# Scattering only the segment sums and projecting only the queries per edge tile, with reordered start and end of a one-core graph attention layer

**Trace summary.** One profiled execution on the slowest core, in us unless ns is written; L12 is line 12 of the kernel. 1 busy time (PEld: TensorE's weight loads), 2 busy tenths in 40 slices (PEclk: granted clock), 3 DMA queues, 4 the chain that ended last, 5 costly groups with the idle time before them and its releaser, 6 DMA issues.

```text
span 985.5 us, 17562 instructions
## 1 busy us (share of the span) xinstructions
PE 913.7 (93%) x6307; PEld 828.7 (84%) x6307; DVE 838.1 (85%) x1936; ACT 552.0 (56%) x1166; POOL 542.7 (55%) x508
## 2 busy tenths in 40 slices
PE   0499999999999999999999999999999999999941
PEld 0499999899899999999999999999999999999810
DVE  3598888989989899898898998989989989899741
ACT  1366656656566566565665655655656656666400
POOL 2654555665565565565565565566555656555131
PEclk9999999999999999999999999999999999999955
DMA  4355445455555555555555555655555655555221
GB/s 143 95 176 171 152 154 184 163 165 186 165 177 180 169 172 187 179 168 185 181 175 173 190 172 170 183 182 170 188 171 169 194 172 172 189 180 167 73 81 18
DMA packets 66997, 161.09 MB, mean 163 GB/s; under 512 B 13982, under 2 KB 29558, under 8 KB 66910
## 3 DMA queue, kind: packets, MB, share of 16 engines
q1 hardware_dynamic: 46502, 109.77, 33.5%
q0 software_dynamic: 18864, 48.88, 17.5%
q10 hardware_dynamic: 1544, 1.32, 0.4%
HBM read 98.04 MB, written 64.31 MB: 165 GB/s over the span
## 4 chain that ended last, share of the span: by engine, by line
PE 92%; DVE 2%; DMA 2%; issue 1%; POOL 1%; ACT 1%; SPq 0%; DVEq 0%; POOLq 0%; ACTq 0%
PE ps_y L1137 19%; PE ps_y L1142 9%; PE ps_qs L1152 9%; PE ps_kv L1152 9%; PE ps_hT L1125 9%; PE ps_sums L1184 5%; PE ps_qs L1157 5%; PE ps_y L1144 5%; PE ps_kv L1175 5%; PE ps_kv L1157 5%; PE ps_hT_edge L1097 4%; PE ps_kv L1178 2%; PE ps_qs L1162 2%; PE ps_e L1115 2%; PE ps_kv L1167 1%
## 5 line engine op out<-in xcount | busy, mean ns | idle before, releaser
L502 POOL TENSOR_TENSOR rstd<-var_eps,minus_half 128x6 f32<-128x6 f32 x98 | 133.3, 1360 | 261.6 <-DVE var_eps L865 261.6
L510 POOL DMA_INDIRECT x_edge<-in_x,tile_rows x196 | 202.1, 1031 | 76.7 <-issue 59.9
L627 ACT ACTIVATE normed<-x_in,shift,rstd 128x256 f32<-128x256 f32 x391 | 221.2, 591 | 0.0
L1137 PE MATMUL ps_y<-w_qs_high,hT_high 128*128 128x256 f32 (+1 forms) x782 | 218.5, 302 | 0.0
L1137 PE MATMUL ps_y<-w_qs_low,hT_high 128*128 128x256 f32 (+1 forms) x782 | 202.3, 281 | 0.0
L843 DVE TENSOR_TENSOR hT_low<-ps_hT,hT_high 128x512 fp32r<-128x512 f32 x196 | 134.2, 685 | 41.0 <-ACT hT_high L647 40.3
L880 DVE TENSOR_TENSOR x_in<-ps_y,x_in 128x512 f32<-128x512 f32 x196 | 134.4, 686 | 34.1 <-PE ps_y L1144 33.4
L1142 PE MATMUL ps_y<-w_qs_high,hT_low 128*128 128x256 f32 (+1 forms) x782 | 155.9, 281 | 0.0
L1137 PEld LDWEIGHTS ps_y<-w_qs_high,hT_high 128*128 128x128 f32 (+1 forms) x782 | 147.8, 189 | 0.0
L1137 PEld LDWEIGHTS ps_y<-w_qs_low,hT_high 128*128 128x128 f32 (+1 forms) x782 | 147.7, 189 | 0.0
L523 POOL DMA_INDIRECT out_rows<-final,tile_rows x98 | 102.6, 1047 | 53.5 <-issue 19.1
(11 more groups left out here) (152 smaller groups left out, 1928.4 us busy)
## 6 DMA issues: line engine op xcount, KB each, us to landing
x_in<-in_x SPq DMA_DIRECT2D x97, 512.0 KB, 6.2
out_rows<-x_in SPq DMA_DIRECT2D x97, 512.0 KB, 3.2
dst_row<-dst_table SPq DMA_DIRECT2D x98, 64.0 KB, 5.5
x_edge<-in_x,tile_rows POOLq DMA_INDIRECT x196, 3.3
e_in<-in_edge_attr,tile_rows POOLq DMA_INDIRECT x98, 6.2
out_rows<-final,tile_rows POOLq DMA_INDIRECT x98, 2.5
final<-dst_table SPq DMA_DIRECT2D x7, 56.0 KB
x_in<-in_x SPq DMA_DIRECT2D x1, 336.0 KB, 6.4
```

The costliest lines, as they stand in the source:

```text
L502: pool.tensor_tensor(rstd[n % AHEAD][:, :], var_eps[:, :], minus_half[:, :], ALU.pow)\
L510: pool.indirect_dma_start(out=to, out_offset=None, in_=table[:, :], in_offset=bass.IndirectOffsetOnAxis(ap=tile_rows[:, n, k:k + 1], axis= ...
L627: done = act.activation(normed[0:p, j, :], x_in[n % XR][0:p, j, :], ACT.Relu, scale=rstd[r][0:p, 2 + j:3 + j], bias=shift[r][0:p, 2 + j:3 ...
L1137: pe.matmul(at, hT[pair][:, k, c, 0:p], w_qs[part][:, c, D:2 * D], start=c == 0 and part == 0, stop=False)
```

**Timings so far.**

| what | us |
|---|---|
| time, median of 3 runs | 987.05 (986.74 to 988.0) |
| the profiled execution, its own time | 987.26 |
| span of the profiled execution | 985.5 |
| TensorE (PE) busy | 913.7 (93%) |
| VectorE (DVE) busy | 838.1 (85%) |
| ScalarE (ACT) busy | 552.0 (56%) |
| GpSimd (POOL) busy | 542.7 (55%) |
| first and last query-and-skip matmul | 39.1 and 928.9 |
| window 60 to 900: PE, DVE, ACT, POOL busy | 839.8, 761.7, 513.1, 492.3 |
| window 60 to 900: share of the DMA engines | 0.55 |
| load of the end rows near the end of the chain (963.43) | 6.20 |

**Task.**

```python
h = jnp.maximum(_layernorm(x), 0.0)
q, k, v = h @ Wq + bq, h @ Wk + bk, h @ Wv + bv      # (n, 8, 32)
e = edge_attr @ We
k_j = k[src] + e; v_j = v[src] + e; q_i = q[dst]
alpha = sum(q_i * k_j, axis=-1) / sqrt(32)
ex = exp(alpha - segment_max(alpha, dst)[dst])
alpha = ex / segment_sum(ex, dst)[dst]
out = segment_sum(v_j * alpha, dst) + h @ Ws + bs
return x + out
```

**Modification.** The indirect scatter adds to the stored node rows instead of writing over them. The edge tile therefore projects its destination rows with Wq alone (256 columns instead of 512), and `skip_and_x` is gone; the value bias less the key bias is added with the sums. The gather buffers go from four to three and are now released by the transposes of the edge attributes. The weights are loaded after the raw indices, in five transfers instead of ten; the first two rstd computations on GpSimd stand between the first gathers. In the last four steps two tiles are weighed per step (one in the last), and the seven tiles left after the steps use two buffers for the weighted values and two banks for the sums, each sum being added one tile later. Rows of the tiles' ends are loaded in two parts.

```diff
-    LAG = BEHIND + 1
     STORED = 2
 
+    HURRY = TILES - 4
+    WEIGHED = HURRY - BEHIND + 7
+
+    RR = 4
+
+    def weighed_in(n):
+        if n < HURRY:
+            return range(max(n - BEHIND, 0), max(n - BEHIND + 1, 0))
+        first = HURRY - BEHIND + 2 * (n - HURRY)
+        return range(first, min(first + 2, WEIGHED))
+
     AHEAD = 3
-    ER = AHEAD + 1
+    ER = AHEAD
 
     XR = AHEAD + 2
+    SCATTERED = weighed_in(TILES - 2)[-1] + 1
...
-        dst_row = [sb(f"dst_row{u}", [P, P]) for u in range(2)]
+        dst_row = [sb(f"dst_row{r}", [P, P]) for r in range(RR)]
...
-        weighted = sb("weighted", [P, D])
+        weighted = [sb(f"weighted{u}", [P, D]) for u in range(2)]
...
-        ps_qs = bank("ps_qs")
+        ps_q_bank = bank("ps_q")
         ps_kv = bank("ps_kv")
         ps_e = bank("ps_e")
-        ps_sums = ps_sums_bank[:, 0:D]
+
+        def ps_sums(m):
+
+            if m < WEIGHED:
+                return ps_sums_bank[:, m % 2 * D:(m % 2 + 1) * D]
+            return (ps_sums_bank, ps_y[0])[(m - WEIGHED) % 2][:, 0:D]
...
+            sp.wait_ge(s_final, WEIGHED)
+            for e, p in enumerate((0, P - 1)):
+                sp.dma_start(end_rows[e][0:WEIGHED, :], final[p:p + 1, 0:WEIGHED, :]).then_inc(s_end_rows, 16)
...
             def gather(n):
                 r = n % ER
-                wait(pool, s_part, n + 1 - ER)
+                wait(pool, s_eT, n + 1 - ER)
...
-                    bounds_check=N - 1, oob_is_err=False).then_inc(s_scattered, 16)
+                    bounds_check=N - 1, oob_is_err=False, compute_op=ALU.add).then_inc(s_scattered, 16)
 
             def step(n):
                 if n + AHEAD < TILES:
                     gather(n + AHEAD)
                 if n + AHEAD - 1 < TILES:
                     rstd_of(n + AHEAD - 1)
-                if n >= LAG:
-                    if n == LAG:
+                for m in weighed_in(n - 1):
+                    if m == 0:
                         pool.wait_ge(s_cols, 4)
-                    scatter(n - LAG, n - STORED + 1)
+                    assert m + BEHIND - STORED - 1 <= n - STORED + 1
+                    scatter(m, n - STORED + 1)
...
-            for n in range(AHEAD):
-                gather(n)
+            gather(0)
             for n in range(AHEAD - 1):
+                gather(n + 1)
                 rstd_of(n)
             for n in range(TILES):
                 step(n)
-            for m in range(TILES - LAG, TILES):
+            for m in range(SCATTERED, TILES):
...
-            for k, given in enumerate((bq, bv, bk)):
+
+            act.wait_ge(s_raw, 96)
+            for w, given in ((given_qs[:, :, 0:D], Wq), (given_qs[:, :, D:2 * D], Ws),
+                             (given_kv[:, :, 0:D], Wk), (given_kv[:, :, D:2 * D], Wv), (given_e, We)):
+                act.dma_start(w, given.rearrange("(c p) d -> p c d", p=P)).then_inc(s_weights, 16)
+            for k, given in enumerate((bq, bk, bs)):
                 act.dma_start(bias_row[:, k * D:(k + 1) * D], given.rearrange("(a b) -> a b", a=1))\
                     .then_inc(s_bias_in, 16)
-            act.dma_start(bs_row[:, :], bs.rearrange("(a b) -> a b", a=1)).then_inc(s_bias_in, 16)
-            for c in range(KC):
-                for w, given in ((given_qs[:, c, 0:D], Wq), (given_qs[:, c, D:2 * D], Ws),
-                                 (given_kv[:, c, 0:D], Wk), (given_kv[:, c, D:2 * D], Wv),
-                                 (given_e[:, c, :], We)):
-                    act.dma_start(w, given[c * P:(c + 1) * P, :]).then_inc(s_weights, 16)
+            act.dma_start(bias_vk[:, :], bv[:].partition_broadcast(P)).then_inc(s_bias_in, 16)
+            act.dma_start(bias_k_all, bk[:].partition_broadcast(P)).then_inc(s_bias_in, 16)
...
-            def skip_and_x(n):
-                dve.wait_ge(s_qs, n + 1)
-                dve.tensor_tensor(final[:, n, :], ps_qs[:, D:2 * D], x_edge[n % ER][:, 1, :], ALU.add)\
-                    .then_inc(s_part, 1)
...
-            def add_sums(m):
-                dve.wait_ge(s_sums, m + 1)
-                dve.tensor_tensor(final[:, m, :], final[:, m, :], ps_sums, ALU.add).then_inc(s_final, 1)
+            def add_sums(m, last):
+
+                dve.wait_ge(s_sums, last + 1)
+                dve.tensor_tensor(final[:, m, :], ps_sums(m), bias_vk[:, :], ALU.add).then_inc(s_final, 1)
...
-                behind = n - BEHIND
                 ahead = n + AHEAD - 1
-                if behind >= 0:
-                    segments(behind)
+                for m in weighed_in(n):
+                    segments(m)
                 low_of_eT(n)
-                if behind >= 0:
-                    weigh(behind)
+                for m in weighed_in(n):
+                    weigh(m)
                 if ahead < TILES:
                     edge_statistics(ahead)
-                skip_and_x(n)
...
+            dve.wait_ge(s_weights, 16 * 5)
...
+            edge_statistics(0)
+            node_statistics(0)
+            edge_statistics(1)
+            shifts(0)
+            node_statistics(1)
             low_of_hT(0)
+            shifts(1)
             for n in range(TILES):
                 step(n)
             maxima(GROUPS - 1)
             sums_of(GROUPS - 1)
-            for m in range(TILES - BEHIND, TILES):
+            for m in range(WEIGHED, TILES):
                 segments(m)
                 weigh(m)
-                add_sums(m)
+                if m > WEIGHED:
+                    add_sums(m - 1, m - 1)
+            add_sums(TILES - 1, TILES - 1)
...
-            def product(to, which, w, low_ready=None):
+            def product(to, which, w, n, low_ready=None):
 
                 high, low = (part[:, which, :, :] for part in hT_edge)
                 for c in range(KC):
                     for part in range(2):
-                        pe.matmul(to, high[:, c, :], w[part][:, c, :], start=c == 0 and part == 0,
+                        pe.matmul(to, high[:, c, :], w[part][:, c, 0:n], start=c == 0 and part == 0,
                                   stop=False)
                 if low_ready:
                     low_ready()
                 for c in range(KC):
-                    pe.matmul(to, low[:, c, :], w[0][:, c, :], start=False, stop=False)
+                    pe.matmul(to, low[:, c, :], w[0][:, c, 0:n], start=False, stop=False)
 
             def project_dst(n):
                 pe.wait_ge(s_hT_edge, n + 1)
-                product(ps_qs[:, :], 1, w_qs, lambda: pe.wait_ge(s_hT_low, n + 1))
-                pe.matmul(ps_qs[:, :], ones2[:, :], bias2[:, 0:2 * D], start=False, stop=True)\
-                    .then_inc(s_qs, 1)
+                product(ps_q, 1, w_qs, D, lambda: pe.wait_ge(s_hT_low, n + 1))
+                pe.matmul(ps_q, ones2[:, :], bias2[:, 0:D], start=False, stop=True)
 
             def project_src(n):
-                product(ps_kv[:, :], 0, w_kv)
-                pe.matmul(ps_kv[:, 0:D], ones2[:, :], bias2[:, 2 * D:3 * D], start=False, stop=False)\
+                product(ps_kv[:, :], 0, w_kv, 2 * D)
+                pe.matmul(ps_kv[:, 0:D], ones2[:, :], bias2[:, D:2 * D], start=False, stop=False)\
...
             def segment_sums(m):
                 pe.wait_ge(s_weighted, m + 1)
-                pe.matmul(ps_sums, same[m % 2][:, :], weighted[:, :], start=True, stop=True).then_inc(s_sums, 1)
+                pe.matmul(ps_sums(m), same[m % 2][:, :], weighted[m % 2][:, :], start=True, stop=True).then_inc(s_sums, 1)
...
-                    segment_sums(n - BEHIND)
+                for m in weighed_in(n):
+                    segment_sums(m)
```

More of the change, by code:

```diff
@@ L98, in build @@
         ones2 = sb("ones2", [P, P], F32R)
-        bias2 = sb("bias2", [P, 4 * D], F32R)
+        bias2 = sb("bias2", [P, 3 * D], F32R)
+        bias_vk = sb("bias_vk", [P, D])
         ident = sb("ident", [P, P])
@@ L209, in build @@
         ps_falls = ps_kv[0:1, 0:TILES]
-        ps_tab = ps_qs
+        ps_tab = ps_q_bank
+        ps_q = ps_q_bank[:, 0:D]
         given_qs = x_in[AHEAD][:, :, :].rearrange("p j d -> p (j d)").rearrange("p (c n) -> p c n", c=KC)
@@ L216, in build @@
         SPLITS = ((w_qs, given_qs), (w_kv, given_kv), (w_e, given_e))
-        spare_row = v_ring[0:1, 0:JT, :].rearrange("p j d -> p (j d)")
-        bias_row = spare_row[:, 0:3 * D]
-        bs_row = spare_row[:, 3 * D:4 * D]
+        bias_row = v_ring[0:1, 0:3, :].rearrange("p j d -> p (j d)")
         bias_high = bias2[0:1, :]
-        bias_low = v_ring[0:1, 4:6, :].rearrange("p a d -> p (a d)").bitcast(F32R)
-        bias_low_k = weighted[0:1, :].bitcast(F32R)
-        bias_low_s = qk[0:1, :].bitcast(F32R)
+        bias_low = v_ring[0:1, 3:6, :].rearrange("p a d -> p (a d)").bitcast(F32R)
+        bias_k_all = qk[:, :]
         limit = final[:, TILES - 2, 0:TILES]
@@ L257, in build @@
         s_bias2 = sem("bias2_ready")
+        s_bias_vk = sem("bias_v_less_k_ready")
         s_w_diff = sem("weights_v_less_k_ready")
@@ L279, in build @@
```

(82 more changed lines are left out.)

**Outcome.** The edit saved 7.6% of the run time.

The changed kernel takes 912.53 us (median of four runs, 912.16 to 912.94) against 987.22 us, a ratio of 0.924 (95% interval 0.923 to 0.926). It is faster by 74.7 us. Its profiled execution has a span of 911.1 us, against 985.5.

The account below looks back on a forecast made before the run. The prediction took TensorE to bound the 98 steps, with VectorE close behind at 91%. Its terms summed as 987 - 78 + 18 - 8 - 13 - 2 + 3 = 907 us, range 887 to 930.

Parts of the forecast that it names:

- The price of the columns: Query product in the 98 steps: seven matmuls go from 1.62 to 0.82 us, 0.80 us a step, 78 us in all.
- What VectorE takes back: Steps with a group's maxima and sums: TensorE waits for the low part, giving back 1.3 us per group, 18 us.
- The steps: The 98 steps: 78 us off for narrower products, 18 given back over 14 groups, 3 for extra tiles.
- the three extra tiles: Last steps: weighing three extra tiles there costs 3 us.
- The addition that VectorE lost: VectorE in each step: one addition of 0.41 us less, its work falling from 8.29 to 7.88 us.
- The rival, an adding scatter so costly that GpSimd sets the step: Scatter holds GpSimd over 4 us: step 9.7 us, time about 1017 us; chance of a slower kernel 0.03.
- The start: Before the steps: index load beside the weights, first rstd behind nine gathers; 8 us taken off.
- The end: Behind the steps: 13 us saved by pipelining seven tiles, 2 by a shorter last load of end rows.
- The pipelined last seven tiles: At the end: seven tiles at about 1.3 us replace ten in series at 2.27 us each, saving 13 us.
- the 2 us for a shorter last load of the end rows: At the end: the shorter last load of end rows saves 2 of its 6.2 us.

**Why the prediction was right, and where its terms missed.**

The prediction said 907 us in a range of 887 to 930; the kernel takes 912.5. The main cause is what it named: TensorE bounds the 98 steps, and each edge tile now has a query product of 256 columns instead of 512. Plain steps went from 9.10 to 8.30 us. With only the product made 512 columns wide again the kernel took 972.3 us, 59.8 more, and its group of seven steps took 64.28 us, exactly what it took before the change.

**The price of the columns was right.** It took 0.80 us a step, from 256-column matmuls that already stood in the trace of the kernel before at 0.118 us against 0.232 for 512 columns; the plain steps gained 0.81. The Trainium skill, "TensorE: Matmul & The Clock Gate", section "Step-by-step: what each phase is for", says that a matmul's throughput is the number of columns in cycles; the trace agrees in that half the columns took half the time, at a granted clock of 1.00 (the 2.4 GHz level).

**What VectorE takes back was right in kind and size.** The prediction said that TensorE's gain is cut by 1.3 us a group, because VectorE's work on a group's maxima and sums makes TensorE wait for the low part of the edge tile. Measured is 7 times 0.81 less 4.46, that is 1.21 us: 0.92 in the step behind the sums, 0.28 in the step with the sums and nothing to speak of in the one with the maxima. The prediction did not work the 1.3 out of its estimates for the steps with the maxima and the sums (8.9 and 9.5 us of VectorE's work against 8.34 of TensorE's would give 1.7), so that it came so close is partly luck. The cause of the larger part is shown by the run with the reciprocal on one column only, which leaves the other shares wrong: it took 901.2 us, 11.4 less, because the step behind the sums fell from 9.66 to 8.86 us. In the changed kernel the weight load for the low part of the edge tile waits 0.94 us there, against 0.25 in the kernel before and 0.16 with the short reciprocal. The Trainium skill, "VectorE: DVE Perf Modes", section "First, the fixed hardware budget", says that a reciprocal is an iterative divide with a repeat count of 8; the trace agrees only in that the reciprocal is slow, 0.94 us against 0.28 for a multiplication of the same 56x128 elements, and no run here shows the count.

**The steps came out close to the forecast.** The prediction took 78 us off them and gave 18 back for the groups and 3 for the extra tiles of the last steps, 57 in all; measured is 59.7. With 0.81 us in each of 98 steps the gain would be 79.4 us; it is 59.7. Of the 19.7 lost, 13.3 lie in the eleven full groups from step 14 to 90, 3.8 in the first fourteen steps, where two steps, in which VectorE also makes the tables for the scatters and the tiles' ends, gained nothing (9.00 and 9.03 us before, 9.11 and 9.05 after), and 2.6 in the last steps. Of these 2.6 the three extra tiles account for about 1.4 (their steps took 8.71 to 8.79 us instead of 8.30), half of the 3 that the prediction took.

**The addition that VectorE lost was not what bought the time.** The prediction counted it as 0.41 us a step of relief beside the average load of VectorE. With one addition a step put back the kernel took 914.4 us, 1.9 more, although VectorE was busy for 28.8 us more. In a plain step the addition falls into 0.50 us in which VectorE waits for ScalarE's high part anyway; in the step with the sums it finds a gap of 0.14 us and in the one behind it none, and the group of seven grew by 0.20 us. VectorE's load on average says little here; only where it falls in the order counts.

**The rival, an adding scatter so costly that GpSimd sets the step, did not come about.** The scatter did get dearer: an adding scatter holds GpSimd for 1.65 us instead of 1.05, far from the over 4 us (4.2, by its step of 9.7 us less 5.5 for gathers and rstd) that the prediction priced as the way to a slower kernel. GpSimd has that room, busy for 66% of the span: with scatters that only write the kernel took 913.0 us, no less than with adding ones. The Trainium skill, "DMA: Bandwidth & Descriptors", section "SWDGE vs HWDGE vs iDMA", says that accumulating transfers can be issued by GpSimd alone; in this trace GpSimd's queue carries them, with 28352 packets instead of 18864 and the same 48.9 MB, and no run here issued them from another engine.

**The start was taken too large: 8 us forecast, 4.3 measured.** The prediction argued from a faster index load and from a first rstd (the reciprocal standard deviations, made by GpSimd) that no longer waits behind nine gathers. Both came: the first gather started 4.5 us earlier (16.59 against 21.12 us) and the first rstd 7.5 us earlier (26.91 against 34.40). The step that failed is that all of this would reach the first product. VectorE turns the rstd into the shift for normalising, and the changed kernel puts the statistics of the second edge tile ahead of the first shift in VectorE's order. They waited until 30.93 us for the second tile's gathers, the last of which, of its edge attributes, stands with 6.68 us on the chain of waits, while the first rstd had been ready since 28.27. The first shift so came at 31.54 instead of 35.81 us, 4.3 us earlier, and the first query product with it. No run put the old order of VectorE back, so this is read from the trace alone. With the weights no longer held back behind the indices, the first query product started at 37.8 us instead of 34.8. The weights themselves did not delay that gather by sharing the transfer engines with it: they had landed at 18.91 us, and it was issued at 24.23.

**The end was taken too large: 15 us forecast, 10.4 measured.** The pipelined last seven tiles gave what was said: 9.7 us from the shares to the last addition of sums against 22.7 for ten in series, 13.0 less. The step that failed is the 2 us for a shorter last load of the end rows (the first and last row of each tile, for segments that cross tiles). That load was no longer the last to arrive. SyncE had put the write of the ends' table behind its wait for the 91st tile, and that table's way through memory (7.79 and 4.53 us on the chain) ended last, so that the stretch behind the last addition grew from 23.1 to 25.7 us. With the table written ahead of that wait the kernel took 910.0 us, 2.5 less. The gain of the steps, 2.7 us above the forecast, made up for part of the 8.3 us that the start and the end fell short.

**What to carry to other kernels.**

Price a narrower matmul by rows of that width in the same trace, then subtract what the second-busiest engine takes back at the places where its work is bunched: average load hides both the gap that swallows an extra operation and the bunch that stalls the first engine. When a serial stretch is shortened, look at what ran beside it and at the order of each engine's and each queue's waits, for one of these ends last next. An operation that gets dearer on an engine with room costs nothing; check the room before counting it.

**What the runs showed of the hardware.**

An indirect scatter of 128 rows of 1 KB with addition costs GpSimd 1.65 us to issue against 1.05 us without, and raises its queue's packets from 18944 to 28352 and the share of the transfer engines from 16.2% to 23.9%, for the same 48.9 MB. The time did not change with it (913.0 us without, 912.5 with).

The same small table was written and read back in 7.79 and 4.53 us on the chain in one order, and in 3.80 and 7.79 us when it was written 1.8 us earlier: of the 12.3 us only 0.7 were saved by the transfers themselves. Why the two legs changed places was not tested; the addition in the scatters is not the reason for the long write, which took 7.72 us with scatters that only write as well.
